# Mamba scan with a mixture bias on eight cores: the first chunk's prologue rebuilt, the statistics of the layer norm on VectorE, D*x on TensorE

## The chip, the cores and the metric

The kernel runs on the 8 cores of one Trainium2 chip, each with its own part of the work and no exchange between them. The metric is device time in microseconds (us) of the slowest core.

## The reference

The input x has 4 batches of 2048 tokens with 4096 features. All but the last line works on the normalized x.

```python
xn = layernorm(x)                      # over the 4096 features, eps 1e-5
# state space part: 16 states per feature
dt_in, B, C = split(xn @ x_proj_w.T)   # 128, 16 and 16 columns
dt = softplus(dt_in @ dt_proj_w.T + dt_proj_b)
h = exp(dt * A) * h + dt * B_t * xn_t  # for each token, A = -exp(A_log)
y = sum_n(h * C_t) + D * xn
# router part: 64 experts, the 8 with the largest softmax scores
w_dense = top8(softmax(xn @ router_w.T + router_bias))
ffn = xn * sum(w_dense) + w_dense @ expert_bias
out = x + y + ffn
```

## The kernel before, in words

Each core takes one batch and half of the features (DH = 2048), but normalizes and projects all 4096. The tokens go in four chunks of 512 (TB), a chunk in four token tiles of 128 (NTT = 4, tile r).

**Preparing a tile.** `sp_x` loads 128 tokens x 4096 features (2 MB) into one of two places of `xt`. Mean and variance follow, then `act_norm` normalizes in place on ScalarE (four parts). TensorE transposes 8 pieces of 512 (`pe_tr`) and multiplies them by the joined weights `wcat` (`pe_pj`, into `fpj`). The transposed piece is copied out of PSUM as bfloat16 (`xn16`) and, for this core's half of the features (pieces 0 to 3), in float32 into the staging tile `stg`, which `sp_spill` writes to DRAM (`xns`). `stg` has two halves, so piece 2 may be copied only once the spill of piece 0 has landed, piece 3 once that of piece 1 has. Behind the projection come the softmax (`dve_mx`, `act_sm`), the mean split into bfloat16 parts (`act_mean`), the expert weights (`dve_w`, `pe_wt`, `act_wt`) and the rows for B, C and w (`pe_xt2`, `act_xt2`, `sp_bc`, `sp_wr`).

**The main loop.** Chunk k is worked in 16 groups g (128 features each) of 8 steps j, two states per step: 512 steps q in all. A step is: `act_exp` (two exponentials, L713), `pe_b` (B times u by diagonal matrices in `bd`, L459), `dve_scan` (two scans, L848), `act_hst` (keeps the last state, not in the last chunk, L698), `pool_c` (times C, from `crep`, L935) and `pe_s` (sums the states into `acc`, L484). aE and hE have three buffers, hC five, `be` two. Once per group come `act_dt` and `act_ut` (softplus and transposed u), `pool_u` (u = dt * xn), `act_f` (w + D + ..., L684), `pool_f` (times xn, L942) and `dve_fin` (adds `acc`, L865); `sp_xn`, `sp_xp` load xn twice in two layouts, `sp_out` stores.

**What sets the order.** Every engine runs a fixed list. Beside the scans of chunk k the tiles of chunk k + 1 are prepared: `slots(q)` gives the four tiles with their phase, `ph` = step of the chunk minus 28 c for tile c. Before the change phases 0 to 7 are `act_stats` (sums and sums of squares of a quarter of a tile on ScalarE, L542), 8 is `act_chain`, 9 to 12 `act_norm`, 14 to 21 `act_ev`, 23 to 28 the projection's and the softmax's rest. In the last group of a chunk ScalarE also builds the diagonals of the next (`act_diag`). The last chunk prepares nothing.

**The prologue** prepares the four tiles of chunk 0 with nothing beside them. There VectorE makes the statistics (`dve_bn`, L788 and L791), and the two engines share the evacuation: ScalarE the even pieces (L585 to `xn16`, L590 to `stg`), VectorE the odd ones (L819, L824). Tile r + 2 is loaded when tile r has been transposed. VectorE's list has the statistics of tile r + 1 ahead of its first evacuation of tile r.

## Time and profile before

| | |
|---|---|
| median of 3 runs | 1735.88 us (1735.79 to 1738.35) |
| profiled execution: time, span | 1737.91 us, 1736.4 us |
| spans of the eight cores | 1723.7 to 1736.4 us |
| busy: TensorE (matmul), VectorE, ScalarE, GpSimd | 79%, 78%, 71%, 79% |
| chain that ended last | PE 29%, issue 20%, ACT 20%, DVE 15%, POOL 11%, DMA 4% |
| mean granted clock of TensorE | 0.957 of full speed (slowest core) |
| moved to and from HBM | 126.84 MB, 73 GB/s on average |

The profile is of one execution, on its slowest core. PE is TensorE, DVE VectorE, ACT ScalarE, POOL GpSimd, SP SyncE (which issues all DMAs); L848 is line 848 of the kernel. Idle time is put down to what ended it. Busy time of PE is of modelled, pipelined matmuls.

### The profile page before, as it was taken

Reading aid. Unit: us, or ns where it says so; the run is one execution under the profiler, and the core shown is the slowest. Engines: PE = TensorE matmul, PEld = TensorE weight load, DVE = VectorE, ACT = ScalarE, POOL = GpSimd, SP = SyncE. Lnnn points to the kernel's source line nnn. Section 1 sums busy time; section 2 is a strip of 40 time slices with the busy share of each in tenths; the row PEclk is TensorE's granted clock in tenths of the full one; section 3 lists DMA queues with packets and bytes.
Section 4 is the critical chain, followed back from the end, with each engine's and each line's share of the span. In section 5 each row is a group of like instructions: output and inputs, shape, how many; then the busy total and the mean of one; then the engine's idle time right before and its main releaser. Section 6 shows DMA issues by size and latency. Waiting matters only on the chain.

```text
span 1736.4 us, 49641 instructions; the slowest of 8 cores (1723.7 to 1736.4 us)
## 1 busy us (share of the span) xinstructions
...
## 2 busy tenths in 40 slices
...
GB/s 241 132 169 122 99 32 105 32 77 66 57 77 135 50 81 50 87 36 102 32 106 64 100 92 51 84 47 62 27 56 38 126 39 38 39 38 38 39 39 19
DMA packets 123601, 126.84 MB, mean 73 GB/s; under 512 B 75298, under 2 KB 108706, under 8 KB 120994
## 3 DMA queue, kind: packets, MB, share of 16 engines
...
q8 instruction: 148, 2.42, 0.6%
...
## 4 chain that ended last, share of the span: by engine, by line
PE 29%; issue 20%; ACT 20%; DVE 15%; POOL 11%; DMA 4%; DVEq 1%; ACTq 1%; SPq 0%; POOLq 0%
DVE ring L848 13%; PE be L459 10%; PE acc L484 9%; ACT ring L713 8%; POOL ring L935 6%; POOL us L922 4%; ACT bd L656 3%; DMA xt_sb<-x 3%; PE scr L383 3%; PE scr L432 2%; PE fpj L403 2%; ACT dump L542 2%; ACT xt_sb L572 1%; ACT dts L665 1%; ACT hst L698 1%
## 5 line engine op out<-in xcount | busy, mean ns | idle before, releaser
L848 DVE TENSOR_TENSOR_SCAN ring<-ring,hst,be 128x512 f32<-128x512 f32 x1024 | 1241.2, 1264 | 291.1 <-ACT ring L713 201.9
L935 POOL TENSOR_TENSOR ring<-ring,crep 128x1024 f32<-128x1024 f32 x512 | 1205.3, 2372 | 245.7 <-DVE ring L848 241.6
L459 PE MATMUL be<-bd,uts 64*128 64x128 f32 x8192 | 615.9, 291 | 116.0 <-DVE ring L848 114.1
L713 ACT ACTIVATE ring<-dts,a_neg 128x512 f32<-128x512 f32 x1024 | 671.7, 710 | 22.5 <-DVE ring L848 22.1
L459 PEld LDWEIGHTS be<-bd,uts 64*128 64x128 f32 x8192 | 521.2, 193 | 275.8 <-issue 275.0
L484 PE MATMUL acc<-ring,idf 64*64 64x256 f32 x8192 | 575.0, 397 | 9.8 <-POOL ring L935 9.7
L484 PEld LDWEIGHTS acc<-ring,idf 64*64 64x64 f32 x8192 | 271.1, 135 | 147.4 <-issue 39.6
L922 POOL TENSOR_TENSOR us<-dts,xnt 128x512 f32<-128x512 f32 x64 | 81.5, 1273 | 86.4 <-DMA xnt<-xns 86.4
L674 ACT ACTIVATE uts<-scr 128x512 f32<-128x512 f32 x64 | 38.1, 596 | 124.5 <-PE scr L432 124.5
L665 ACT ACTIVATE dts<-scr,bvec_sb 128x512 f32<-128x512 f32 x64 | 43.6, 681 | 94.2 <-PE scr L425 94.2
L585 ACT ACTIVATE xn<-scr 128x512 bf16<-128x512 f32 x96 | 57.3, 596 | 74.7 <-PE fpj L403 63.0
L432 PE MATMUL scr<-idf,us 128*128 128x128 f32 x256 | 42.5, 291 | 84.0 <-POOL us L922 84.0
L542 ACT ACTIVATE dump<-xt_sb 128x1024 bf16<-128x1024 f32 x96 | 100.3, 1044 | 0.2
L403 PE MATMUL fpj<-wcat,xn 128*128 128x224 bf16 x512 | 75.2, 272 | 26.5 <-DVE stg L824 18.2
L432 PEld LDWEIGHTS scr<-idf,us 128*128 128x128 f32 x256 | 28.1, 146 | 112.1 <-issue 112.1
L698 ACT ACTIVATE hst<-ring 128x2 f32<-128x2 f32 x384 | 74.6, 194 | 16.3 <-DVE ring L848 15.9
L383 PE MATMUL scr<-idf,xt_sb 128*128 128x128 f32 x384 | 62.3, 285 | 25.5 <-ACT dts L665 14.8
L942 POOL TENSOR_TENSOR f<-f,xnp 128x512 f32<-128x512 f32 x64 | 81.7, 1277 | 0.0
L572 ACT ACTIVATE xt_sb<-xt_sb,mom 128x1024 f32<-128x1024 f32 x64 | 77.5, 1229 | 2.5 <-DVE mom L883 2.5
L383 PEld LDWEIGHTS scr<-idf,xt_sb 128*128 128x128 f32 x384 | 40.2, 140 | 59.1 <-issue 59.1
L403 PEld LDWEIGHTS fpj<-wcat,xn 128*128 128x128 bf16 x512 | 48.6, 101 | 42.4 <-issue 39.4
L383 PE MATMUL be<-idf,xt_sb 128*128 128x128 f32 x128 | 26.8, 356 | 39.6 <-ACT xt_sb L572 39.6
...
## 6 DMA issues: line engine op xcount, KB each, us to landing
...
xns<-stg SPq DMA_DIRECT2D x128, 128.0 KB, 2.4
...
xnp<-xns SPq DMA_DIRECT2D x128, 128.0 KB, 3.2
out<-f SPq DMA_DIRECT2D x128, 128.0 KB, 2.5
...
```

The costliest lines, as they stand in the source:

```text
L383: ti = T.transpose(out[:, m * 128 : (m + 1) * 128], xt_of(r)[:, (4 * i + m) * 128 : (4 * i + m + 1) * 128], idf[:])
L403: mi = T.matmul(fpj[:, 0:224], half(xn16, i & 1)[:, m * 128 : (m + 1) * 128], wc3[:, dc, :], start=(dc == 0), stop=False, skip_group_check ...
L432: ti = T.transpose(scr[:, c * 128 : (c + 1) * 128], half(us, g & 1)[:, c * 128 : (c + 1) * 128], idf[:])
L459: mi = T.matmul(be[q & 1][:, h * 512 + c * 128 : h * 512 + (c + 1) * 128], half(uts, g & 1)[h * 64 : h * 64 + 64, c * 128 : (c + 1) * 128] ...
L484: mi = T.matmul(acc[h * 64 : h * 64 + 64, ch * 512 : ch * 512 + HT], idf[ch * 64 : ch * 64 + 64, ch * 64 : ch * 64 + 64], half(hC[q % 5], ...
L542: A.activation(dump[:], xt_of(r)[:, m * 1024 : (m + 1) * 1024], AF.Copy if p < 4 else AF.Square, bias=0.0, scale=1.0, accum_out=part[:, (r ...
L572: A.activation(x1, x1, AF.Identity, bias=mo(r, 6), scale=mo(r, 5)).then_inc(a_n, 1)
L698: A.activation(hst[:, dc * N + 2 * j : dc * N + 2 * j + 2], src, AF.Copy, bias=0.0, scale=1.0).then_inc(a_he, 1)
L713: A.activation(half(aE[q % 3], i), half(dts, g & 1), AF.Exp, bias=0.0, scale=a_neg[:, n : n + 1]).then_inc(a_ex, 1)
L848: V.tensor_tensor_scan(out, half(aE[q % 3], i), b, hst[:, n : n + 1], Op.mult, Op.add).then_inc(v_sc, 1)
L922: G.tensor_tensor(half(us, g & 1).rearrange("p (c h t) -> p h c t", c=NTT, h=2), half(dts, g & 1).rearrange("p (h c t) -> p h c t", c=NTT, ...
L935: G.tensor_tensor(hC[q % 5], hE[q % 3], crep[:, j * 1024 : (j + 1) * 1024], Op.mult).then_inc(g_c, 1)
```

## The change

- **Prologue, loads.** Tiles 2 and 3 of chunk 0 have places of their own: `bd` and the upper half of `crep`, which are free until the main loop. SyncE issues x0, the small vectors, the joined weights in four quarters, x1, x2, x3, then the two small weights, without a wait. GpSimd casts quarter by quarter.
- **Prologue, order.** The statistics of tile r + 1 stand behind VectorE's piece 3 of tile r (tile 1's behind piece 7 of tile 0); ScalarE's chain and normalizing of tile r + 1 between its pieces of tile r. A transpose waits for its quarter of the normalizing alone. Behind tile 3, dt goes ahead of the mean and w, `sp_xn(0)` ahead of the last rows, and VectorE builds six of the eight diagonals, the first ahead of the softmax weights.
- **Statistics.** In chunks 0 to 2 phases 0 to 7 are one bn_stats each on VectorE, behind the scans of the step; `act_stats` is gone, `act_chain` has four operations instead of eight and stands in phase 9, `act_norm` in 10 to 13.
- **D*x.** A new tile `idd` holds diagonal matrices with D (16 small operations on VectorE at the start). `pe_s` adds four matmuls of them with xn at the first step of a group. `act_f` is gone, and `pool_f` multiplies xn by w, read by a broadcast, straight away.

```diff
@@ -195,6 +187,11 @@
         return t[:, i * TB : (i + 1) * TB]
 
     def xt_of(r):
+
+        if r == 2:
+            return bd[:, 0:D]
+        if r == 3:
+            return crep[:, D : 2 * D]
         return xt[:, (r & 1) * D : (r & 1) * D + D]
...
     def sp_x(r):
-        if r >= 2:
-            if r - 2 < NTT:
-                SY.wait_ge(p_tr0, 8 * (r - 1))
+        if r >= NTT:
+            if r - NTT < 2:
+                SY.wait_ge(p_tr0, 8 * (r - NTT + 1))
             else:
                 SY.wait_ge(p_scr, filled(("tr", r - 2, 7)))
-        SY.dma_start(xt_of(r), d_x[r * 128 : (r + 1) * 128, :]).then_inc(l_x[r & 1], 16)
+        SY.dma_start(xt_of(r), d_x[r * 128 : (r + 1) * 128, :]).then_inc(l_x[r & 3], 16)
 
     def sp_spill(r, i):
...
-        SY.dma_start(ring[:, 0 : NDF * 224], d_wcat[:, :]).then_inc(l_w, 16)
-        sp_x(1)
+        for i in range(4):
+            SY.dma_start(ring[:, i * 1792 : (i + 1) * 1792],
+                         d_wcat[:, i * 1792 : (i + 1) * 1792]).then_inc(l_w[i], 16)
+        for r in range(1, NTT):
+            sp_x(r)
         SY.dma_start(crep[:, 0:DH], d_dtw[:, :]).then_inc(l_dw, 16)
         SY.dma_start(crep[0:NE, DH : 2 * DH], d_eb[:, :]).then_inc(l_dw, 16)
         for r in range(NTT):
             for i in range(4):
                 sp_spill(r, i)
-            sp_x(r + 2)
+            if r == 1:
+                sp_x(NTT)
             if r >= 1:
                 sp_bc(r - 1)
                 sp_wr(r - 1)
+        sp_xn(0)
         sp_bc(NTT - 1)
+        SY.wait_ge(g_w, 6)
+        SY.wait_ge(p_tr0, 8 * NTT)
+        sp_reload(0, 0)
         sp_wr(NTT - 1)
-        sp_xn(0)
-        SY.wait_ge(g_w, 3)
-        for j in range(NJ):
+        sp_reload(0, 1)
+        sp_xp(0)
+        sp_ws(0)
+        for j in range(2, NJ):
             sp_reload(0, j)
-            if j == 1:
-                sp_ws(0)
-                sp_xp(0)
         for q in range(NQ):
             g, j = divmod(q, NJ)
             if j == 0 and g + 1 < NG:
@@ -345,6 +350,8 @@
             for r, ph in slots(q):
                 if 16 <= ph < 20:
                     sp_spill(r, ph - 16)
+                if r == NTT and ph == 9:
+                    sp_x(r + 1)
                 if ph == 22 and r + 2 < NK * NTT:
                     sp_x(r + 2)
                 if ph == 27:
...
@@ -366,8 +373,7 @@
 
         if r < NTT:
             out = trb[i & 3]
-            if i == 0:
-                T.wait_ge(a_n, 4 * (r + 1))
+            T.wait_ge(a_n, 4 * r + i // 2 + 1)
             u = 8 * r + i - 4
...
@@ -474,10 +474,14 @@
+            T.wait_ge(l_xn[g & 1], 16 * (g // 2 + 1))
+            for ch in (0, 1):
+                for h in (0, 1):
+                    T.matmul(acc[h * 64 : h * 64 + 64, ch * 512 : ch * 512 + HT],
+                             idd[ch * 64 : ch * 64 + 64, dc * 64 : dc * 64 + 64],
+                             half(xnt, g & 1)[ch * 64 : ch * 64 + 64, h * HT : (h + 1) * HT],
+                             start=False, stop=False)
...
@@ -493,8 +497,9 @@
                     T.wait_ge(l_set, 64)
+                if r == 0 and i & 1:
+                    T.wait_ge(g_w, i // 2 + 1)
                 if i >= 1:
                     pe_pj(r, i - 1)
                 if r >= 1 and i == 2:
@@ -503,9 +508,9 @@
                     pe_wt(r - 1)
             pe_pj(r, 7)
         pe_xt2(NTT - 1)
+        T.wait_ge(g_w, 6)
+        pe_dt(0)
         pe_wt(NTT - 1)
-        T.wait_ge(g_w, 3)
-        pe_dt(0)
         pe_ut(0)
         T.wait_ge(v_ev0, 4 * NTT)
...
@@ -532,42 +537,19 @@
             pe_s(q)
 
 
-    def act_stats(r, p):
-
-        m = p & 3
-        if p == 0:
-            A.wait_ge(l_x[r & 1], 16 * (r // 2 + 1))
-        if r > NTT or p:
-            A.wait_ge(a_st, 14 * (r - NTT) + p)
-        A.activation(dump[:], xt_of(r)[:, m * 1024 : (m + 1) * 1024],
-                     AF.Copy if p < 4 else AF.Square, bias=0.0, scale=1.0,
-                     accum_out=part[:, (r & 1) * 8 + p : (r & 1) * 8 + p + 1]).then_inc(a_st, 1)
-
     def act_chain(r):
-        n0 = 14 * (r - NTT)
-        pt = part[:, (r & 1) * 8 : (r & 1) * 8 + 8]
-        A.wait_ge(a_st, n0 + 8)
-        A.activation(dump[:, 0:4], pt[:, 0:4], AF.Copy, bias=0.0, scale=-1.0 / D,
-                     accum_out=mo(r, 0)).then_inc(a_st, 1)
-        A.activation(dump[:, 4:8], pt[:, 4:8], AF.Copy, bias=0.0, scale=1.0 / D,
-                     accum_out=mo(r, 1)).then_inc(a_st, 1)
-        A.wait_ge(a_st, n0 + 10)
-        A.activation(mo(r, 2), mo(r, 0), AF.Square, bias=0.0, scale=1.0).then_inc(a_st, 1)
-        A.wait_ge(a_st, n0 + 11)
-        A.activation(mo(r, 3), mo(r, 2), AF.Identity, bias=mo(r, 1), scale=-1.0).then_inc(a_st, 1)
-        A.wait_ge(a_st, n0 + 12)
-        A.activation(mo(r, 4), mo(r, 3), AF.Ln, bias=eps_sb[:, 0:1], scale=1.0).then_inc(a_st, 1)
-        A.wait_ge(a_st, n0 + 13)
+
+        A.wait_ge(v_bn0, r + 1)
+        A.activation(mo(r, 4), mo(r, 1), AF.Ln, bias=eps_sb[:, 0:1], scale=1.0).then_inc(a_st, 1)
+        A.activation(mo(r, 3), mo(r, 0), AF.Copy, bias=0.0, scale=-1.0).then_inc(a_st, 1)
+        A.wait_ge(a_st, 3 * r + 1)
         A.activation(mo(r, 5), mo(r, 4), AF.Exp, bias=0.0, scale=-0.5).then_inc(a_st, 1)
-        A.wait_ge(a_st, n0 + 14)
-        A.activation(mo(r, 6), mo(r, 0), AF.Copy, bias=0.0, scale=mo(r, 5)).then_inc(a_e1, 1)
+        A.wait_ge(a_st, 3 * r + 3)
+        A.activation(mo(r, 6), mo(r, 3), AF.Copy, bias=0.0, scale=mo(r, 5)).then_inc(a_e1, 1)
 
     def act_norm(r, p):
         if p == 0:
-            if r < NTT:
-                A.wait_ge(v_nm0, r + 1)
-            else:
-                A.wait_ge(a_e1, r - NTT + 1)
+            A.wait_ge(a_e1, r + 1)
         x1 = xt_of(r)[:, p * 1024 : (p + 1) * 1024]
         A.activation(x1, x1, AF.Identity, bias=mo(r, 6), scale=mo(r, 5)).then_inc(a_n, 1)
...
@@ -673,29 +654,11 @@
-    def act_f(g):
-
-        k, dc = divmod(g, NDC)
-        if dc == 0:
-            A.wait_ge(l_ws[k & 1], 32 * (k // 2 + 1))
-        if g >= 2:
-            A.wait_ge(l_out[g & 1], 32 * (g // 2))
-        for ch in (0, 1):
-            ai = A.activation(half(f1, g & 1)[:, ch * HT : (ch + 1) * HT],
-                              wsb[:, (k & 1) * HT : (k & 1) * HT + HT], AF.Identity,
-                              bias=dvec[:, 2 * dc + ch : 2 * dc + ch + 1], scale=1.0)
-        ai.then_inc(a_f, 1)
-
...
+        for p in range(4):
+            act_norm(0, p)
         for r in range(NTT):
-            A.wait_ge(v_bn0, r + 1)
-            A.activation(mo(r, 4), mo(r, 1), AF.Ln, bias=eps_sb[:, 0:1], scale=1.0).then_inc(a_rs0, 1)
-            A.wait_ge(a_rs0, 2 * r + 1)
-            A.activation(mo(r, 5), mo(r, 4), AF.Exp, bias=0.0, scale=-0.5).then_inc(a_rs0, 1)
-            for p in range(4):
-                act_norm(r, p)
             if r >= 1:
                 act_xp(r - 1)
             act_ev(r, 0)
@@ -732,20 +692,29 @@
                 act_xt2(r - 1)
                 act_sm(r - 1)
                 act_mean(r - 1)
-            act_ev(r, 4)
-            act_ev(r, 6)
-            if r >= 1:
+            if r == 0:
+                act_ev(r, 4)
+                act_ev(r, 6)
+            if r + 1 < NTT:
+                act_chain(r + 1)
+                act_norm(r + 1, 0)
+                act_norm(r + 1, 1)
+            if r:
+                act_ev(r, 4)
+            if r + 1 < NTT:
+                act_norm(r + 1, 2)
+                act_norm(r + 1, 3)
+            if r:
+                act_ev(r, 6)
                 act_wt(r - 1)
         act_xp(NTT - 1)
         act_xt2(NTT - 1)
         act_sm(NTT - 1)
+        act_dt(0)
         act_mean(NTT - 1)
         act_wt(NTT - 1)
-        act_dt(0)
+        act_ut(0)
         A.wait_ge(a_xp, NTT)
-        act_diag(0, 0)
-        act_diag(0, 2)
-        act_ut(0)
         A.wait_ge(v_set, 2)
         A.wait_ge(v_ev0, 4 * NTT)
         for q in range(NQ):
@@ -756,19 +725,15 @@
                 act_diag(0, 6)
             if j == 2 and g + 1 < NG:
                 act_dt(g + 1)
-            if j == 4:
-                act_f(g)
             if j == 5 and g + 1 < NG:
                 act_ut(g + 1)
             if g % NDC == NDC - 1 and g + 1 < NG:
                 act_diag(g // NDC + 1, j)
             for r, ph in slots(q):
-                if 0 <= ph < 8:
-                    act_stats(r, ph)
-                if ph == 8:
+                if ph == 9:
                     act_chain(r)
-                if 9 <= ph < 13:
-                    act_norm(r, ph - 9)
+                if 10 <= ph < 14:
+                    act_norm(r, ph - 10)
                 if 14 <= ph < 22:
                     act_ev(r, ph - 14)
                 if ph == 23:
...
 
-    def dve_bn(r):
-
-        V.wait_ge(l_x[r & 1], 16 * (r // 2 + 1))
-        for m in range(8):
-            vi = V.bn_stats(bns[:, m * 6 : m * 6 + 6], xt_of(r)[:, m * 512 : (m + 1) * 512])
-        vi.then_inc(v_st0, 1)
-        V.wait_ge(v_st0, r + 1)
-        V.bn_aggr(mom[:, (r & 3) * 8 : (r & 3) * 8 + 2], bns[:]).then_inc(v_bn0, 1)
+    def dve_bn(r, m):
+
+        if m == 0:
+            V.wait_ge(l_x[r & 3], 16 * (r // 4 + 1))
+            if r:
+                V.wait_ge(v_bn0, r)
+        vi = V.bn_stats(bns[:, m * 6 : m * 6 + 6], xt_of(r)[:, m * 512 : (m + 1) * 512])
+        if m == 7:
+            vi.then_inc(v_st0, 1)
+            V.wait_ge(v_st0, r + 1)
...
@@ -875,37 +830,44 @@
-        dve_bn(0)
+        for m in range(8):
+            dve_bn(0, m)
         for r in range(NTT):
-            V.wait_ge(a_rs0, 2 * r + 2)
-            V.scalar_tensor_tensor(mo(r, 6), mo(r, 0), -1.0, mo(r, 5), Op.mult,
-                                   Op.mult).then_inc(v_nm0, 1)
-            if r + 1 < NTT:
-                dve_bn(r + 1)
             dve_ev(r, 1)
             if r >= 1:
                 dve_mx(r - 1)
             dve_ev(r, 3)
+            for m in range(8):
+                if r and r + 1 < NTT:
+                    dve_bn(r + 1, m)
             if r >= 1:
                 dve_w(r - 1)
             dve_ev(r, 5)
             dve_ev(r, 7)
+            for m in range(8):
+                if r == 0:
+                    dve_bn(1, m)
         dve_mx(NTT - 1)
-        for j in range(1, NJ, 2):
+        V.wait_ge(p_tr0, 8 * 3)
+        dve_diag(0)
+        dve_w(NTT - 1)
+        for j in VDIAG[1:]:
             dve_diag(j)
...
             dve_scan(q, 1)
-            if kind(q) == "Y":
-                dve_c(q, 0)
-                dve_c(q, 1)
             for r, ph in slots(q):
+                if 0 <= ph < 8:
+                    dve_bn(r, ph)
                 if ph == 24:
                     dve_mx(r)
                 if ph == 26:
...
@@ -937,14 +899,22 @@
 
     def pool_f(g):
 
-        G.wait_ge(a_f, g + 1)
+        k, dc = divmod(g, NDC)
+        if dc == 0:
+            G.wait_ge(l_ws[k & 1], 32 * (k // 2 + 1))
+        if g >= 2:
+            G.wait_ge(l_out[g & 1], 32 * (g // 2))
         G.wait_ge(l_xp[g & 1], 32 * (g // 2 + 1))
-        G.tensor_tensor(half(f1, g & 1), half(f1, g & 1), half(xnp, g & 1), Op.mult).then_inc(g_f, 1)
+        G.tensor_tensor(pair(half(f1, g & 1)),
+                        wsb[:, (k & 1) * HT : (k & 1) * HT + HT].unsqueeze(1).to_broadcast([128, 2, HT]),
+                        pair(half(xnp, g & 1)), Op.mult).then_inc(g_f, 1)
 
     def gpsimd_program():
         G.iota(idi[:], pattern=[[1, 128]], base=0, channel_multiplier=-1).then_inc(g_set, 1)
-        G.wait_ge(l_w, 16)
-        G.tensor_copy(wcat16[:], ring[:, 0 : NDF * 224]).then_inc(g_w, 1)
+        for i in range(4):
+            G.wait_ge(l_w[i], 16)
+            G.tensor_copy(wcat16[:, i * 1792 : (i + 1) * 1792],
+                          ring[:, i * 1792 : (i + 1) * 1792]).then_inc(g_w, 1)
         G.wait_ge(l_dw, 32)
         G.tensor_copy(dtw16[:], crep[:, 0:DH]).then_inc(g_w, 1)
```

The order moves at three places. SyncE at the start of the program (xt_sb, bd and crep take tiles of x; stg is the staging tile); before, then after:

```order
L315 DMA ring<-wcat 128x7168
L231 DMA xt_sb<-x 128x4096
L317 DMA crep<-dtw 128x2048
L318 DMA crep<-eb 64x2048
L243 DMA xns<-stg 128x4x64 x8
L231 DMA xt_sb<-x 128x4096
```

```order
L315 DMA ring<-wcat 128x1792 x4
L231 DMA xt_sb<-x 128x4096
L231 DMA bd<-x 128x4096
L231 DMA crep<-x 128x4096
L319 DMA crep<-dtw 128x2048
L320 DMA crep<-eb 64x2048
L243 DMA xns<-stg 128x4x64 x16
```

Two loads of 2 MB that stood behind spills now stand ahead of the first spill.

VectorE from the last operation of the prologue into the main loop; before, then after:

```order
L807 RECIPROCAL smx<-smx 128x1
L808 SCALAR_TENSOR_TENSOR e<-xpn,smx,e 128x64
L809 RECIPROCAL smx<-mom 128x1
L811 SCALAR_TENSOR_TENSOR wdt<-smx 128x1
L812 TENSOR_SCALAR wdt<-e,smx 128x64
L848 SCALAR_TENSOR_TENSOR ring<-ring,hst,be 128x512 x21
L865 TENSOR_TENSOR f<-acc,f 128x512
```

```order
L799 TENSOR_SCALAR bd<-id,bnat 128x64 x40
L813 SCALAR_TENSOR_TENSOR ring<-ring,hst,be 128x512 x2
L755 BN_STATS bns<-xt_sb 128x6
L813 SCALAR_TENSOR_TENSOR ring<-ring,hst,be 128x512 x2
L755 BN_STATS bns<-xt_sb 128x6
```

Behind each pair of scans (shown here as SCALAR_TENSOR_TENSOR) of a step in phases 0 to 7 stands one bn_stats.

ScalarE behind tile 3 of the prologue, from the softmax to the first exponentials; before, then after:

```order
L620 ACTIVATE smx<-smx 128x8
L628 ACTIVATE wdt<-mom 128x1
L629 ACTIVATE mh<-mom 128x1
L631 ACTIVATE wdt<-mh,wdt 128x1
L634 ACTIVATE mh<-wdt 128x1
L636 ACTIVATE wdt<-mh,wdt 128x1
L644 ACTIVATE wd<-scr 67x2x64
L646 ACTIVATE bc<-scr 1x128
L665 ACTIVATE dts<-scr,bvec_sb 128x512
L668 ACTIVATE dts<-dts 128x512
L656 ACTIVATE bd<-id,bnat 128x64 x16
L674 ACTIVATE uts<-scr 128x512
```

```order
L602 ACTIVATE smx<-smx 128x8
L646 ACTIVATE dts<-scr,bvec_sb 128x512
L649 ACTIVATE dts<-dts 128x512
L609 ACTIVATE wdt<-mom 128x1
L610 ACTIVATE mh<-mom 128x1
L612 ACTIVATE wdt<-mh,wdt 128x1
L615 ACTIVATE mh<-wdt 128x1
L617 ACTIVATE wdt<-mh,wdt 128x1
L625 ACTIVATE wd<-scr 67x2x64
L627 ACTIVATE bc<-scr 1x128
L655 ACTIVATE uts<-scr 128x512
```

The two operations of dt moved ahead of the five of the mean and the two of w, and sixteen of the diagonals are gone from here.

## Rows read from the trace of the kernel before

**Rows 1.** Busy time by window, chunks 1 and 3: length; PE, PEld, DVE, ACT, POOL busy; clock; DMA.

```profile
551.82:968.53 416.71, 340.41 (x4521) 235.37 (x4519) 333.46 (x300) 324.88 (x753) 339.64 (x161) 0.98 0.27 73
...
1382.98:1736.40 353.42, 304.66 (x4245) 207.26 (x4242) 313.44 (x273) 199.93 (x333) 338.60 (x160) 0.97 0.14 39
```

**Rows 2.** Groups of instructions: busy and mean, then idle before them and releasers.

```profile
L848 DVE TENSOR_TENSOR_SCAN ring<-ring,hst,be 128x512 f32<-128x512 f32 x1024 | 1241.2, 1264 | 291.1 <-ACT ring L713 201.9 <-PE be L459 49.5 <-POOL ring L935 35.5
...
L684 ACT ACTIVATE f<-wsb,dvec_sb 128x256 f32<-128x256 f32 x128 | 57.3, 495 | 0.0
```

**Rows 3.** Windows of chunk 1: steps 0-7, 8-13, 14-22, 84-91, 120-127.

```profile
551.82:575.05 23.23, 17.89 (x259) 12.02 (x256) 19.77 (x18) 21.61 (x46) 19.54 (x9) 1.00 0.28 86
575.05:593.41 18.36, 14.10 (x205) 9.80 (x201) 15.29 (x14) 16.70 (x37) 16.96 (x10) 1.00 0.17 45
593.41:623.20 29.79, 27.57 (x357) 19.66 (x353) 22.58 (x19) 21.59 (x45) 23.42 (x11) 1.00 0.36 95
...
825.36:848.83 23.47, 18.64 (x265) 12.77 (x265) 19.63 (x19) 19.74 (x43) 21.18 (x10) 1.00 0.17 46
...
941.15:968.53 27.38, 19.41 (x280) 13.45 (x277) 20.07 (x18) 27.29 (x90) 23.04 (x13) 1.00 0.66 139
```

**Rows 4.** Timeline of ScalarE in chunk 1: last statistics, first and last of the chain.

```profile
572.89 1.04 ACT L542 ACTIVATE dump<-xt_sb 128x1024 bf16<-128x1024 f32 x1
...
575.24 0.19 ACT L550 ACTIVATE dump<-part 128x4 bf16<-128x4 f32 x1
...
577.17 0.29 ACT L563 ACTIVATE mom<-mom 128x1 f32<-128x1 f32 x1
```

**Rows 5.** Timeline of the prologue: start, duration, what; idle before it and releaser.

```profile
25.51 6.16 POOL L947 CAST wcat<-ring 128x7168 bf16<-128x7168 f32 x1 [23.20 <-DMA ring<-wcat]
...
31.97 4.85 DVE L788 BATCH_NORM_STATS2 bns<-xt_sb 128x6 f32<-128x512 f32 x8 [9.38 <-DMA xt_sb<-x]
...
37.43 1.89 POOL L949 CAST dtw<-crep 128x2048 bf16<-128x2048 f32 x1 [5.76 <-DMA crep<-eb]
...
38.19 0.60 ACT L590 ACTIVATE stg<-be 128x512 f32<-128x512 f32 x1 [3.65 <-DMA xns<-stg]
...
47.46 0.43 PE L406 MATMUL fpj<-rb_row,ones 1*128 1x64 f32 x2
...
70.91 4.63 ACT L572 ACTIVATE xt_sb<-xt_sb,mom 128x1024 f32<-128x1024 f32 x4 [0.36 <-DVE mom L883]
...
79.69 4.84 DVE L788 BATCH_NORM_STATS2 bns<-xt_sb 128x6 f32<-128x512 f32 x8 [8.88 <-DMA xt_sb<-x]
...
99.59 1.94 PE L383 MATMUL be<-idf,xt_sb 128*128 128x128 f32 x8 [4.01 <-ACT xt_sb L572]
...
101.32 0.59 ACT L590 ACTIVATE stg<-be 128x512 f32<-128x512 f32 x1
...
104.79 0.60 ACT L590 ACTIVATE stg<-be 128x512 f32<-128x512 f32 x1 [0.22 <-DMA xns<-stg]
...
111.59 0.43 PE L406 MATMUL fpj<-rb_row,ones 1*128 1x64 f32 x2
```

**Rows 6.** Two lines of VectorE: least, median and most ns of one; first and last start.

```profile
L811 DVE SCALAR_TENSOR_TENSOR wdt<-smx x16: 219/2112/2133, 66.7 to 1327.6; 128x1 f32<-128x1 f32 x16
...
L798 DVE MAX8 smx<-xpn x16: 199/202/228, 62.4 to 1318.2; 128x8 f32<-128x64 f32 x16
```

**Rows 7.** Timeline of TensorE and of ScalarE in chunk 1, a transpose stretch.

```profile
601.16 1.09 PE L484 MATMUL acc<-ring,idf 64*64 64x256 f32 x16
...
614.62 0.60 ACT L585 ACTIVATE xn<-scr 128x512 bf16<-128x512 f32 x1 [0.38 <-PE fpj L403]
```

**Rows 8.** The same timeline, the tail up to the first scan.

```profile
122.02 0.34 SPq L290 DMA_DIRECT2D xnt<-xns  x1
...
127.57 1.26 POOL L922 TENSOR_TENSOR us<-dts,xnt 128x512 f32<-128x512 f32 x1 [86.42 <-DMA xnt<-xns]
...
133.20 2.45 DVE L848 TENSOR_TENSOR_SCAN ring<-ring,hst,be 128x512 f32<-128x512 f32 x2 [13.59 <-PE be L459]
```

109 lines of the change are left out of this document (42 added, 67 removed).

## The prediction

> **What bounds the kernel now.** I read the windows first, one per stage, and in each compared every engine's busy time with the length. The rows show two regimes. In the last chunk GpSimd is busy 338.60 us of 353.42: it is the bound there [rows 1]. In a chunk that also prepares the next one (the second, 416.71 us) nobody is: TensorE 340, VectorE 333, ScalarE 325 and GpSimd 340 us. The 64 us by which such a chunk is longer are gaps, and three chunks have them. The groups name the gap: VectorE's scan (1.264 us alone, 1.21 us in a row: 1241.2 us over 1024) waited 201.9 us in all for the exponentials of ScalarE [rows 2]. So I cut the second chunk by what its preparation of a token tile does (four tiles, 28 steps apart). The rows show statistics (steps 0 to 7 of a tile), chain and normalizing (8 to 13), transposes and their evacuation (14 to 22), and the last group, where ScalarE builds the diagonals [rows 3]. Last I read the timeline of the prologue, up to the first scan.
>
> **The change, part by part.**
>
> 1. Statistics on VectorE. ScalarE loses 96 sums of 1.04 us with their accumulator reads; VectorE gets 96 bn_stats and 12 aggregations. What that frees is little: with statistics, ScalarE makes a step in 575.24 - 572.89 = 2.35 us [rows 4], and VectorE's two scans take 2.42 (2 x 1.21) anyway. What it costs: eight bn_stats in a row take 4.84 us [rows 5], 0.605 each, plus 0.47 for the aggregation and its wait: 5.3 us per tile. The four stretches last 96.6 us together now with VectorE busy 19.6 to 19.9 in each [rows 3]. I take them as VectorE-bound afterwards: 4 x (19.75 + 5.3) = 100.2, **+3.6 us** per chunk. Bounds: -3 if scans and statistics pack tighter than busy time says, and +21 (4 x 5.3) if today's gaps stay beside the new work.
>
> In the loop GpSimd runs nearly all the time, and the rows show that this matters for some VectorE operations: a one-column scalar_tensor_tensor takes 0.22 us in the prologue and 2.11 us (median) in the loop, while MAX8, with one tensor input, takes 0.20 in both [rows 6]. bn_stats reads one tensor; the nearest row is MAX8, so I take 0.605 us. The Trainium skill ("SBUF — State Buffer", section Who interferes with whom) says the same of the kind of operation: with at most one SBUF input, outside the two-port modes, VectorE does not contend with GpSimd. By it the 0.605 stands; by the other row each could wait about 1.9 us more, which is a rival below.
>
> 2. The chain. It goes from eight ScalarE operations with two accumulator reads (575.24 to 577.4, 2.14 us [rows 4]) to four, about 1.0 by the same rows. With part 3 it works in steps 8 to 13, where ScalarE is busy 16.70 of 18.36 us [rows 3].
>
> 3. The row w + D leaves ScalarE: two operations of 0.495 us, 0.80 in a row, once per group of eight steps [rows 2]. All four stretches 8 to 13 of a chunk (71.3 us together, 18.4 the longer kind, 17.2 the shorter) hold one. 1.14 + 0.80 = 1.9 us each could go, but GpSimd is busy 16.96 in the longer kind [rows 3], so at most 1.4; I take 1.2: **-4.8 us** per chunk. In the transpose stretches ScalarE waits for TensorE right behind this operation (0.38 us [rows 7]), so half a microsecond each at most, taken as 0.4: **-1.6**. Two more lie in the softmax steps, 0.5 each: **-1.0**. In the last group ScalarE is busy 27.29 of 27.38 us [rows 3]: **-0.9**. In group 14 and in all of the last chunk ScalarE has slack: nothing. GpSimd now reads w by a broadcast in the multiplication it made anyway, at the same size: nothing, and if it were slower by 0.1 us, 6 us over 64 groups.
>
> 4. D*x on TensorE: four matmuls per group, half of the eight that take 1.09 us [rows 7], so 0.55 us x 64 = 35 us of work. In the transpose stretches TensorE is busy 27.57 of 29.79 us [rows 3], so there it counts, once per tile: 4 x 0.5 = **+2.0** per chunk. Elsewhere TensorE has 10% or more free, or waits for GpSimd at that very point.
>
> Per chunk: 3.6 - 4.8 - 1.6 - 1.0 - 0.9 + 2.0 = -2.7 us; three chunks **-8.1 us**.
>
> 5. The prologue. Loads at once help the tiles and hurt the first one. SyncE's transfers land in the order of issue: weights 25.51, x1 31.97, the small weights 37.43, and the first spill, issued at 29.8, only at 38.19, when ScalarE's second copy to the staging tile may go on [rows 5]. Two more tiles (2 MB each, 31.97 - 25.51 = 6.5 us each) now stand ahead of that spill: it lands near 51 us. From there tile 0 took 9.7 us (38.19 to 47.9 [rows 5]); I take 8, since VectorE's spill no longer comes late: tile 0 ends at 59 instead of 47.9. (The Trainium skill, "DMA: Bandwidth & Descriptors", section Queues, rings and completion order, has descriptors consumed in ring order on each engine; it speaks against loading everything first, and the trace agrees at 38.19.) The quarters of the weights save nothing here: the cast stood ready at 31.7, far ahead of 51.
> Tile 1: bn_stats 5.3, chain 1.0, normalizing 4.63 [rows 5] end at 70; evacuations 1.8, a spill and its landing 2.9 (101.9 to 104.79 [rows 5]), two copies 2.2, bn_stats of tile 2 5.3, chain 1.0, normalizing 4.63, the last evacuations and projections 2.8: 90.7. Tile 2 repeats this from its evacuations on: 112. Tile 3 has nothing to prepare beside it: 12.4 us, as now from 99.6 to 112.0 [rows 5]: 124. Each wait for x (8.88 us at tile 3 [rows 5]) is gone, but the normalizing and statistics now stand in line with the evacuations.
> The tail gets shorter. Now 21.2 us pass from 112.0 to the first scan: the diagonals stand ahead of the softmax weights on VectorE, and the load of xnt is issued at 122.02 behind the last w, lands at 127.5, and the scan follows 5.6 us after the product starts [rows 8]. In the new order xnt is issued some 0.9 us behind the tile's end, and dt goes ahead of the mean: 0.9 + 5.4 + 5.6 = 11.9, less if xnt lands in the usual 3.4; I take 11.5. First scan at 124 + 11.5 = 135.5: **+2.3 us**, bounds -10 and +9 (each of three tiles by 2 us, the release of the spill by 3).
>
> Sum: -8.1 + 2.3 = -5.8. The profiled execution took 1737.91 us (span 1736.4): 1732.1 for it. The median of the three runs is 1735.88, 2 us lower, so **1730 us**. A measurement of this kernel can tell 0.2%, 3.5 us, from no change.
>
> **The rivals.**
>
> *A. ScalarE's load was the whole gap* (chance 0.17). For it: 201.9 us of waits for the exponentials. Against: ScalarE's gaps before them are waits for TensorE and GpSimd. It gives all sixteen w + D (12.8) and four chains (4.6) per chunk and no loss in the statistics: -17 x 3 = -52, 1684 at its end; half of it, some 1706, is likelier.
>
> *B. The statistics are paid in full* (0.17; slower). Place: steps 0 to 7 of a tile. If today's gaps there (3.5 to 5.9 us a stretch [rows 3]) come from the path scan, GpSimd, TensorE, ScalarE and not from ScalarE's load, they stay, and 5.3 us are added to each: +21.2 instead of +3.6, 3 x (21.2 - 6.3) + 2.3 = +47, 1783; half of it 1755. It decides from a stretch of 25.7 us on average (24.15 now): then the 6.3 us gained elsewhere in a chunk are gone.
>
> *C. The spills do not wait for the loads* (0.10). Then tile 0 ends 12 us earlier and all behind it: 1718.
>
> *D. The prologue is 8 us longer* (0.06) because a tile's cycle grows by 2 us: 1736, no change.
>
> *E. bn_stats waits for GpSimd* like the one-column operation [rows 6] (0.02): 96 x 1.9 = +180, 1910.
>
> **How the numbers follow.** Forecast 0.48, own range 1722 to 1738; A 0.17, B 0.17, C 0.10, D 0.06, E 0.02. The range 1704 to 1745 holds the forecast, C, D, the likelier half of A and the start of B. Faster by over 0.2%: 0.38 of the forecast, A, C: 0.65. Within: 0.08 and most of D: 0.13. Slower: 0.02, B, E and the rest: 0.22.
>
> **What would show it.** Windows of the second chunk: the statistics stretches at 25 us with VectorE busy throughout, those behind them near 16.6 and the chunk at 414. In the prologue: ScalarE's second copy to the staging tile near 51 us, tile 0 done near 59, bn_stats of tiles 2 and 3 without a wait for a load, the first scan near 135. A first scan before 125, a chunk under 405 or over 420, or bn_stats over 0.7 us in the loop would make this wrong.

## The result: 31 us slower, and the profile after

The changed kernel takes 1767.07 us (median of 4 runs, 1764.21 to 1767.9), the kernel before 1735.84 us beside it (1735.12 to 1738.35): ratio 1.0174, 95% interval 1.0157 to 1.0192. The forecast was 1730 us in a range of 1704 to 1745, so it missed in sign and in range. The profiled execution spans 1766.3 us on its slowest core.

To see where the 31 us arise, I read the start of every step's first scan from both traces, on all eight cores, and take medians over the cores. (Rows 1 to 8 show core 5 alone.) "First scan" ends the prologue; the first three chunks also prepare the next one.

| us | first scan | chunk 0 | chunk 1 | chunk 2 | last chunk |
|---|---|---|---|---|---|
| before | 129.7 | 415.7 | 415.6 | 414.3 | 353.0 |
| changed | 139.3 | 424.8 | 423.0 | 422.6 | 351.4 |
| difference | +9.6 | +9.1 | +7.4 | +8.3 | -1.6 |

The windows of the changed kernel's slowest core, first chunk 1 as in [rows 1], then four stretches of it as in [rows 3] (steps 0 to 7, 8 to 13, 14 to 22, 120 to 127); the columns are those of before:

```profile
568.68:991.79 423.11, 350.46 (x4649) 241.96 (x4647) 352.12 (x337) 278.38 (x637) 339.73 (x161) 0.96 0.27 71
...
568.68:593.55 24.87, 19.27 (x281) 13.21 (x279) 24.59 (x26) 14.13 (x31) 21.17 (x11) 1.00 0.25 70
593.55:612.23 18.68, 14.63 (x207) 9.79 (x206) 15.09 (x14) 14.17 (x27) 16.47 (x8) 1.00 0.20 45
612.23:646.46 34.23, 29.69 (x357) 21.09 (x359) 22.53 (x20) 20.68 (x43) 22.21 (x12) 0.90 0.30 83
...
964.71:991.79 27.08, 19.84 (x288) 13.77 (x286) 20.08 (x19) 26.65 (x88) 22.98 (x13) 1.00 0.60 148
```

ScalarE is relieved as the change says: 278.38 us busy in the chunk instead of 324.88. The chunk is longer all the same, so rival A (ScalarE's load was the whole gap) is out. The statistics stretch is 24.87 us with VectorE busy 24.59, as forecast. The surprise is the third stretch: steps 14 to 22 of a tile, in which TensorE transposes and ScalarE evacuates, take 34.23 us where they took 29.79, with no more work on ScalarE or VectorE, and TensorE's granted clock is 0.90 instead of 1.00.

The timeline of ScalarE, SyncE and TensorE inside that stretch (start, duration; in brackets the idle time before and its releaser):

```profile
618.58 0.59 ACT L572 ACTIVATE stg<-scr 128x512 f32<-128x512 f32 x1
...
621.17 0.60 ACT L567 ACTIVATE xn<-scr 128x512 bf16<-128x512 f32 x1 [0.69 <-PE fpj L408]
624.50 0.60 ACT L572 ACTIVATE stg<-scr 128x512 f32<-128x512 f32 x1 [2.73 <-DMA xns<-stg]
...
618.50 1.27 SPq L297 DMA_DIRECT2D xnp<-xns  x2
619.86 6.21 SPq L243 DMA_DIRECT2D xns<-stg  x6
...
617.16 1.26 POOL L908 TENSOR_TENSOR f<-wsb,xnp 128x512 f32<-128x512 f32 x1
...
621.00 1.16 PE L459 MATMUL be<-bd,uts 64*128 64x128 f32 x16
...
625.24 0.38 PE L430 MATMUL scr<-xp,dtw 128*128 128x512 bf16 x1 [2.05 <-ACT stg L572]
...
628.89 2.08 PE L459 MATMUL be<-bd,uts 64*128 64x128 f32 x16
```

Piece 1 of the tile is in the staging tile `stg` by 616, but its spill is issued only at 619.86, because SyncE's list has the load of `xnp` ahead of it, and that load waits for GpSimd's product `pool_f` (called F from here on), which ends at 618.42, 1.26 us after its start. ScalarE's copy of piece 3 goes into the same place of `stg` and waits 2.73 us for the spill to land. TensorE, whose next transposes need that evacuation, stands idle for 2.05 us, and the clock granted in 626 to 640 us is 0.77 on average; the same sixteen matmuls go from 1.16 to 2.08 us, 1.8 times as long, as at the lower of the clock's two levels (1.2 instead of 2.4 GHz). The kernel before had this wait too; in the same tile of its slowest core it is only 0.43 us long:

```profile
604.36 0.60 ACT L590 ACTIVATE stg<-scr 128x512 f32<-128x512 f32 x1 [0.43 <-DMA xns<-stg]
```

In the prologue the same wait is longer still (ScalarE, tile 0):

```profile
30.83 0.60 ACT L567 ACTIVATE xn<-be 128x512 bf16<-128x512 f32 x1 [2.06 <-PE be L388]
51.67 0.60 ACT L572 ACTIVATE stg<-be 128x512 f32<-128x512 f32 x1 [20.25 <-DMA xns<-stg]
```

### The profile page after: what moved, and what is told of

Read it like the earlier page. It is cut to its first block, busy times and chain, and to the rows that moved or that the text cites. A ratio compares the mean times of both kernels' runs of the same rounds, so it can differ in the third digit from the quotient of the medians.

```text
span 1766.3 us, 50497 instructions; the slowest of 8 cores (1751.6 to 1766.3 us)
## 1 busy us (share of the span) xinstructions
PE 1414.5 (80%) x18576; PEld 981.7 (56%) x18576; DVE 1424.2 (81%) x1441; ACT 1077.1 (61%) x2346; POOL 1367.7 (77%) x651
## 3 DMA queue, kind: packets, MB, share of 16 engines
q1 hardware_dynamic: 123794, 123.66, 25.7%
## 4 chain that ended last, share of the span: by engine, by line
PE 29%; ACT 20%; DVE 19%; issue 18%; POOL 8%; DMA 4%; SPq 1%; DVEq 1%; ACTq 0%; POOLq 0%
DVE ring L813 15%; ACT ring L676 10%; PE be L459 10%; PE acc L488 9%; POOL ring L897 4%; POOL us L884 3%; DMA xns<-stg 3%; ACT xt_sb L554 3%; PE scr L388 3%; PE fpj L408 2%; PE scr L437 2%; ACT bd L637 2%; DVE bns L755 2%; DVE f L820 1%; ACT dts L646 1%
## 5 line engine op out<-in xcount | busy, mean ns | idle before, releaser
L488 PEld LDWEIGHTS acc<-ring,idf 64*64 64x64 f32 x8192 | 276.6, 135 | 140.4 <-issue 22.1
L408 PE MATMUL fpj<-wcat,xn 128*128 128x224 bf16 x512 | 79.6, 284 | 49.3 <-ACT stg L572 29.5
L388 PE MATMUL scr<-idf,xt_sb 128*128 128x128 f32 x384 | 64.6, 292 | 25.3 <-ACT dts L646 14.6
L908 POOL TENSOR_TENSOR f<-wsb,xnp 128x512 f32<-128x512 f32 x64 | 81.7, 1277 | 0.0
L755 DVE BATCH_NORM_STATS2 bns<-xt_sb 128x6 f32<-128x512 f32 x112 | 74.0, 672 | 0.0
L554 ACT ACTIVATE xt_sb<-xt_sb,mom 128x1024 f32<-128x1024 f32 x56 | 68.3, 1230 | 0.2
L637 ACT ACTIVATE bd<-id,bnat 128x64 f32<-128x64 f32 x208 | 52.4, 343 | 0.0
## 6 DMA issues: line engine op xcount, KB each, us to landing
ring<-wcat SPq DMA_DIRECT2D x4, 896.0 KB, 15.7
```

The source lines that it names most:

```text
L388: ti = T.transpose(out[:, m * 128 : (m + 1) * 128], xt_of(r)[:, (4 * i + m) * 128 : (4 * i + m + 1) * 128], idf[:])
L408: mi = T.matmul(fpj[:, 0:224], half(xn16, i & 1)[:, m * 128 : (m + 1) * 128], wc3[:, dc, :], start=(dc == 0), stop=False, skip_group_check ...
L488: mi = T.matmul(acc[h * 64 : h * 64 + 64, ch * 512 : ch * 512 + HT], idf[ch * 64 : ch * 64 + 64, ch * 64 : ch * 64 + 64], half(hC[q % 5], ...
L554: A.activation(x1, x1, AF.Identity, bias=mo(r, 6), scale=mo(r, 5)).then_inc(a_n, 1)
L637: ai = A.activation(diag_of(j, c).rearrange("p (t n) -> p n t", n=2)[:, i, :], id64[:], AF.Copy, bias=0.0, scale=bnat[:, col : col + 1])
L755: vi = V.bn_stats(bns[:, m * 6 : m * 6 + 6], xt_of(r)[:, m * 512 : (m + 1) * 512])
```

## The experiments

Four theories stood at the start. **S**: the wait for the staging tile's spill is the cost, in both places. **N**: the normalisations, moved from steps 9 to 12 to 10 to 13, meet the work on dt and u of step 13. **C**: TensorE's clock falls by itself. **D**: the D matmuls cost more than their time. Ratios are to the kernel before, with 95% intervals.

**1. The normalisations back in steps 9 to 12** of the changed kernel.

```diff
-                if ph == 9:
+                if ph == 8:
                     act_chain(r)
-                if 10 <= ph < 14:
-                    act_norm(r, ph - 10)
+                if 9 <= ph < 13:
+                    act_norm(r, ph - 9)
```

> The changed kernel with one edit: the statistics' chain stands in step 8 and the four normalisations in steps 9 to 12, where the kernel before had them (the change has 9 and 10 to 13, so that a normalisation and the dt bunch meet in step 13). The loop lost about 24 us over three chunks and the prologue 7.7. Theory N (the normalisation in step 13 delays the evacuations behind it, and the late spills then cost 5 us in group 2 of a chunk): the loop gets at least 15 of the 24 us back, 1742 to 1752 us. Theory S (the wait for the staging tile's spill, whatever the order), theory C (TensorE's clock) and theory D (the D matmuls): within 4 us of the changed kernel, 1763 to 1771 us.

Measured: 1752.85 us, ratio 1.0096 (1.0074 to 1.0119). Half of the loop's loss is back (chunks 417.6, 419.4, 420.6). The order matters, but run 8 shows that it does so only while the spill is waited for. F starts 0.98 us ahead of step 16's scan here, as before (0.96 ahead), and 0.16 us behind it in the changed kernel (medians over the 24 tiles 0), so SyncE reaches the spill 1.1 us earlier. This run also speaks on the clock. Two tiles of the same kernel and core, ScalarE first, then the windows around the wait:

```profile
196.81 0.60 ACT L572 ACTIVATE stg<-scr 128x512 f32<-128x512 f32 x1 [0.80 <-DMA xns<-stg]
...
614.08 0.60 ACT L572 ACTIVATE stg<-scr 128x512 f32<-128x512 f32 x1 [2.20 <-DMA xns<-stg]
...
194.00:202.00 8.00, 6.00 (x80) 4.43 (x77) 5.50 (x5) 5.89 (x13) 5.09 (x4) 1.00 0.59 131
...
610.00:620.00 10.00, 6.59 (x68) 5.20 (x65) 5.50 (x5) 5.66 (x12) 5.67 (x3) 0.83 0.49 114
```

Behind a wait of 0.80 us the clock stayed at 1.00 and steps 14 to 23 took 33.7 us; behind 2.20 us it was 0.83 and they took 36.5. So 1.4 us more of waiting came with 2.8 us more of time. Two tiles alone could be chance; all 48 stretches 14 to 22 of tiles 0 and 2 (8 cores, 3 chunks) say the same, with the wait added up in each and its length compared with the kernel of the same loop and four places:

| per stretch, mean | wait for the spill | longer by | clock below 1.00 |
|---|---|---|---|
| before (against run 10) | 0.77 us | 0.80 us | 4 of 48 |
| run 1 (against run 8) | 1.19 us | 1.93 us | 18 of 48 |
| changed (against run 5) | 2.17 us | 3.71 us | 39 of 48 |

Where the clock stayed up, a wait cost about itself; in the changed kernel the loss was 1.7 times the wait. The length of the wait alone does not decide: in the changed kernel waits of 1.4 us stand beside a clock of 1.00 (stretch of 30.2 us) and of 0.95 (31.7 us).

**2. The statistics alone** in the kernel before: bn_stats in steps 0 to 7, the short chain, normalisations in 10 to 13.

```diff
+                if 0 <= ph < 8:
+                    dve_bn1(r, ph)
...
-                if 0 <= ph < 8:
-                    act_stats(r, ph)
-                if ph == 8:
+                if ph == 9:
                     act_chain(r)
-                if 9 <= ph < 13:
-                    act_norm(r, ph - 9)
+                if 10 <= ph < 14:
+                    act_norm(r, ph - 10)
```

> The kernel before with one part of the change alone, in the loop: bn_stats and bn_aggr on VectorE in steps 0 to 7, the short chain in step 9, the normalisations in steps 10 to 13; ScalarE's F stays, the prologue stays. My prediction's terms for it are -4.7 us a chunk, some 1722 us. Theories N and S (the statistics' move is what lengthens group 2): slower by 5 to 8 us a chunk, 1750 to 1760 us. Theory D (the D matmuls and the lost ScalarE step): 1720 to 1732 us.

Measured: 1753.52 us, ratio 1.0097 (1.0076 to 1.0119). With neither D*x nor the new prologue, the chunks are 3.5, 6.5 and 6.8 us longer than before (419.2, 422.1, 421.1). Theory D falls for the loop, and so does my own term, which had them shorter.

**3. D*x alone** in the kernel before.

```diff
+            T.wait_ge(l_xn[g & 1], 16 * (g // 2 + 1))
+            for ch in (0, 1):
+                for h in (0, 1):
+                    T.matmul(acc[h * 64 : h * 64 + 64, ch * 512 : ch * 512 + HT],
+                             idd[ch * 64 : ch * 64 + 64, dc * 64 : dc * 64 + 64],
+                             half(xnt, g & 1)[ch * 64 : ch * 64 + 64, h * HT : (h + 1) * HT],
+                             start=False, stop=False)
...
-            if j == 4:
-                act_f(g)
```

> The kernel before with one part of the change alone: D*x as four matmuls into each accumulator, ScalarE's F gone, GpSimd's product from the broadcast gate; statistics, order of steps and prologue as before. My prediction's terms are +2.0 us a chunk for the matmuls and -3.4 for F's two activations, 1731 us. Theory D: slower by 5 to 8 us a chunk, 1750 to 1760 us. Theories N and S: 1728 to 1738 us.

Measured: 1734.9 us, ratio 0.9987 (0.9977 to 0.9998): 2 us off, and D is out. My terms had given it 1731 us; the chunks are 415.9, 414.0 and 413.8 us.

**4. The prologue alone**: the changed kernel with ScalarE's statistics, chain, order and `act_f` in the loop as before.

> The change's prologue alone; in the loop ScalarE's statistics, its long chain in step 8, normalisations in 9 to 12 and its F, as before. The first scan of the changed kernel started 7.7 us later. If that is the prologue's whole price and nothing of it is given back, 1743 to 1746 us, and the chunks take what they took before (418.6, 416.7, 414.5 us). My prediction's term was +2.3, 1738 us. If the new order of loads (four places, weights in quarters) also costs in the loop, over 1748 us.

Measured: 1748.48 us, ratio 1.0068 (1.0046 to 1.0089). First scan 138.1 (+8.4), chunk 0 at 420.6 (+4.9), the others as before. Of the 4.9 us, 2.4 are step 5 (6.62 us, 4.19 before), where GpSimd waits for the second group's `xnt`. Most of the other half lies in steps 73 to 75, which are steps 17 to 19 of tile 2, and it is the spill again: there ScalarE waits 1.6 us for it (0.6 before), and steps 14 to 22 of the tile take 32.8 us (29.9 before; medians over the cores). F stands where it stood, so something else delayed this spill. The parts add up to 0.97 - 0.13 + 0.68 = 1.52%, against 1.74% (1.57 to 1.92) for all together.

**5. Four places in the staging tile** of the changed kernel.

```diff
-    stg = sb("stg", [128, 2 * TB])
+    stg = sb("stg", [128, 4 * TB])
...
-            u = (4 * r + i) // 2
-            if u:
-                A.wait_ge(l_sp[i & 1], 32 * u)
-            ai = A.activation(half(stg, i & 1), src[:], AF.Copy, bias=0.0, scale=1.0)
+            if r:
+                A.wait_ge(l_sp[i], 32 * r)
+            ai = A.activation(half(stg, i), src[:], AF.Copy, bias=0.0, scale=1.0)
```

> The changed kernel with four places of the staging tile instead of two, each with its own semaphore: a copy into a place waits for the spill of one tile of tokens earlier, no longer for that of two bunches earlier. Theory S (the wait for the spill's landing is what costs, in the prologue 20.25 us on tile 0 and in the loop in steps 17 to 19 of tiles 0 and 2 of a chunk): the first scan comes 15 to 18 us earlier, the chunks get 2 to 4 us each back, 1738 to 1748 us. Theory C (the TensorE clock falls by itself) and theory N alone (the normalisation's place): the loop stays at 423 us a chunk, and only the prologue's gain remains, about 1750 us. If the prologue's wait hides another one behind it (loads of the weights or of x), 1760 us or more.

Measured: 1716.93 us, ratio 0.9906 (0.9891 to 0.992): 50 us under the changed kernel by the medians, 47 by the two ratios. First scan 115.1, chunks 418.6, 413.1, 414.6. ScalarE's longest wait for a spill in the prologue of the slowest core is now this one (VectorE's is 2.31 us, in the same tile 1):

```profile
50.50 0.60 ACT L571 ACTIVATE stg<-be 128x512 f32<-128x512 f32 x1 [0.54 <-DMA xns<-stg]
```

and chunk 1 with its steps 14 to 22 reads:

```profile
537.35:950.72 413.37, 343.35 (x4633) 239.28 (x4647) 351.81 (x336) 278.81 (x637) 339.60 (x161) 0.98 0.28 73
580.91:610.06 29.15, 26.86 (x356) 19.46 (x359) 22.52 (x20) 20.71 (x43) 22.27 (x12) 1.00 0.36 98
```

29.15 us instead of 34.23, and the clock back at 1.00 without anything done for it: it had fallen because of the wait, so theory C falls.

**6. The spills first** in SyncE's list, two places as in the change.

```diff
             g, j = divmod(q, NJ)
+            for r, ph in slots(q):
+                if 16 <= ph < 20:
+                    sp_spill(r, ph - 16)
             if j == 0 and g + 1 < NG:
                 sp_xn(g + 1)
...
-                if 16 <= ph < 20:
-                    sp_spill(r, ph - 16)
```

> The changed kernel with SyncE's list in the loop in another order: in a step the spill stands ahead of the loads of xnt and xnp, so the spill of bunch 1 no longer waits behind the load of xnp for GpSimd's product (in the changed kernel that product starts 0.16 us behind the scan of step 16, 1.1 us later than before, and the spill of bunch 1 is issued 2.9 us behind it instead of 1.8). Theory Q (this queue is what makes the spill late): steps 17 to 19 of tiles 0 and 2 get their 3.3 us back in each of six tiles, 15 to 20 us, 1748 to 1752 us. Theory N or C: within 4 us of 1767 us.

Measured: 1736.92 us, ratio 1.0015 (1.0005 to 1.0025), 30 us under the changed kernel (28 by the ratios) by the order of one list. Steps 17 to 19 of tiles 0 and 2 are 11.0 us (14.4 changed, 11.1 before), the chunks 414.0, 413.1, 414.4. It gained more than the 20 us I gave it: chunk 0's step 5 fell as well (3.54 us, 6.68 changed), which is not explained; it differs from core to core in both kernels, 2.9 to 8.3 us here and 3.1 to 9.1 us there. SyncE's timeline for the same tile (compare the order with the one above):

```profile
603.50 0.91 SPq L243 DMA_DIRECT2D xns<-stg  x2
605.94 1.26 SPq L297 DMA_DIRECT2D xnp<-xns  x2
607.29 4.27 SPq L243 DMA_DIRECT2D xns<-stg  x4
```

**7. The loads of x for tiles 2 and 3 behind the first spills**, two places.

```diff
-        for r in range(1, NTT):
-            sp_x(r)
+        sp_x(1)
...
                 sp_spill(r, i)
+                if r == 0 and i == 1:
+                    sp_x(2)
+                    sp_x(3)
```

> The changed kernel with the loads of x for tiles 2 and 3 issued behind tile 0's first two spills instead of ahead of them. The 4 MB of the two loads take some 14 us at the 295 GB/s that the stretch 30 to 51 us moves. Theory P (a spill lands only when all the loads issued before it have): tile 0's wait of 20.25 us becomes 6 to 9 us and the first scan comes 8 to 13 us earlier, 1754 to 1759 us. If the spill's landing hangs on the sharing of the engines, not on the order of issue, under 4 us, 1763 us or more.

Measured: 1748.54 us, ratio 1.0087 (1.0072 to 1.0103). ScalarE on core 0, beside 51.67 [20.25] of the changed kernel:

```profile
38.07 0.60 ACT L574 ACTIVATE stg<-be 128x512 f32<-128x512 f32 x1 [6.77 <-DMA xns<-stg]
```

The 13.6 us by which the spill lands earlier are the two loads that no longer stand ahead of it, and the first scan came 14.8 us earlier (124.5), more than the 8 to 13 us expected. The small urgent store had waited for the loads issued before it. The Trainium skill ("DMA: Bandwidth & Descriptors", section Queues, rings and completion order) has descriptors consumed in ring order on each DMA engine. The trace agrees: issued at 28.7 us in both kernels, the spill was released at 38.07 instead of 51.67.

**8. Four places and the normalisations in 9 to 12.**

> The changed kernel with both edits: four staging places, and the chain in step 8 with the normalisations in 9 to 12. If the two are one cause seen twice (the late spill), 3 us at most under the kernel with four places alone in the loop; if the normalisation in step 13 costs by itself (that step took 5.07 us, 3.14 before), 1 us per tile 0 and 2 more, 1730 to 1738 us. Either way it should be no slower than the kernel before: 1725 to 1738 us.

Measured: 1717.72 us, ratio 0.991 (0.9895 to 0.9925), the same as with four places alone. Step 13 of tile 0 does fall (5.04 to 3.91 us), but step 14 takes most of it back (2.37 to 3.19): theory N has no cost of its own in the time.

**9. All waits out**: four places, spills first, x of tiles 2 and 3 later, and the second group's `xnt` loaded ahead of the last six reloads of C.

> The changed kernel with four staging places, spills ahead of the loads of xnt and xnp in SyncE's list, the loads of x for tiles 2 and 3 behind tile 0's first two spills, and the load of the second group's xnt ahead of the last six reloads of C (in the kernel with four places GpSimd's first product of the second group waited 5.2 us for that load, and step 5 of the first chunk took 8.44 us). If the waits are separate: first scan near 110 us (115.1 with four places alone), chunks at 413 us each, last chunk 351.5, so 1700 to 1710 us. If with four places the order of the loads no longer matters in the prologue, the first scan stays at 115 us and 1709 to 1715 us result.

Measured: 1712.45 us, ratio 0.9869 (0.9854 to 0.9884). Step 5 of chunk 0 fell from 8.44 to 2.94 us and chunk 0 to 414.2; the first scan stayed at 115.2 where 110 had been expected if the waits were separate. Tile 1 then waits 3.51 us for its spill, behind the loads that were moved:

```profile
56.30 0.60 ACT L575 ACTIVATE stg<-be 128x512 f32<-128x512 f32 x1 [3.51 <-DMA xns<-stg]
```

**10. The kernel before with four places**, nothing else.

> The kernel before with four staging places and nothing else. If the wait for the spill is a cost that the change brought in, the kernel before gains little: its own waits are 3.7 and 2 us in the prologue and 0.4 us in a loop tile, 1727 to 1733 us. If the two places cost the kernel before as much as the changed one, below 1722 us, and then the change itself would be worth nothing with the wait out of the way.

Measured: 1728.96 us, ratio 0.9964 (0.995 to 0.9978). First scan 128.9, chunks 414.2, 413.6, 412.8: the old kernel lost 6 us to this wait (1734.91 us beside it).

**11. Statistics alone, with four places.**

> The kernel before with the statistics on VectorE in the loop (as in the run with the statistics alone, 1753.5 us) and four staging places. Theory S: all of that run's loss comes from the wait, so the loop falls to what my terms gave it, 2 to 5 us a chunk under the kernel before with four places: 1716 to 1726 us. If the statistics on VectorE cost something by themselves in steps 0 to 7 that nothing gives back, it stays above the kernel before with four places, 1732 us or more.

Measured: 1726.17 us, ratio 0.995 (0.9933 to 0.9966). Against 1753.52 with two places: the wait was worth 27 us there (26 by the ratios), and without it the statistics' move is 2.8 us under run 10, within what the two intervals leave open.

**12. Run 9 with the loop's part of the change undone**: only the new prologue stays of the change.

> The kernel of the run with all waits out, with the loop's part of the change undone: ScalarE's statistics, its long chain in step 8, its normalisations in 9 to 12 and its F, as in the kernel before; the new prologue, the four staging places and the order of the loads stay. It prices statistics and D*x in the loop with the spill's wait gone. My prediction's terms gave them -8.1 us in all: this kernel would take 1720 to 1721 us against 1712.5. By the chunk lengths of the runs so far (413.6 us with the change's loop, 413.6 us with the loop before and four places; last chunk 351.5 against 353.1) they are worth 1 to 3 us, 1713 to 1716 us.

Measured: 1711.93 us, ratio 0.9853 (0.9837 to 0.987), no different from run 9 by the intervals, and below the 1713 to 1716 expected. No gain of statistics on VectorE and D*x on TensorE can be seen in the loop once the waits are gone. Of the 24 us against the kernel before, some 14 are the prologue (first scan 115.9), with the staging places and the order of the transfers that make it pay; some 6 are the first three chunks (414.0, 412.5, 413.0), which run 10 gained by the staging places alone. Run 12 and run 9 beat both kernels, by 1.3 to 1.5% the one before.

## Why the prediction was wrong, by its own steps

The three chunks were to lose 8.1 us and gained 24.8; the first scan was to come 2.3 us later and came 9.6 later. Of the 33 us missed in the chunks, 24 are the wait for the spill, which no term of the sum held (run 5 takes it out, and the three chunks then add up to 0.7 us over before). The other 9 are gains that did not come.

The stretches by the same medians, the four tiles of a chunk added up, mean of the first three chunks. The last column compares two kernels without the spill's wait, run 9 against run 10 (with the old prologue and loop).

| us per chunk | before | changed | difference | forecast | run 9 - run 10 |
|---|---|---|---|---|---|
| steps 0 to 7 | 96.1 | 101.2 | +5.1 | +3.6 | +3.2 |
| steps 8 to 13 | 71.4 | 69.4 | -2.0 | -4.8 | -1.9 |
| steps 14 to 22 | 121.0 | 126.0 | +5.0 | -1.6 + 2.0 = +0.4 | -1.0 |
| softmax steps and last two groups | 126.2 | 126.4 | +0.2 | -1.9 | -0.5 |

**Step 1, statistics.** Right in mechanism: VectorE fills the stretch (24.59 of 24.87 us), which costs 3.2 us more per chunk with the waits out (3.6 forecast) and 5.1 in the changed kernel, 0.8 of it the longer step 5 of chunk 0. The bn_stats are not slowed like the one-column operation of [rows 6]. One operation lasts least, median and most, in ns, in the kernel before (all in the prologue, GpSimd all but idle) and in the changed kernel (96 of the 112 in the loop):

```profile
L788 DVE BATCH_NORM_STATS2 bns<-xt_sb x32: 672/676/695, 16.3 to 83.9; 128x6 f32<-128x512 f32 x32
...
L755 DVE BATCH_NORM_STATS2 bns<-xt_sb x112: 658/672/691, 16.7 to 1296.4; 128x6 f32<-128x512 f32 x112
```

The 0.605 us of the prediction is the spacing of eight in a row, which overlap a little; in the loop the next scan starts 0.58 us after a bn_stats. Rival E is out; so is rival B, whose point of decision was a stretch of 25.7 us: it is 101.2 / 4 = 25.3. The time lay in B's range by another mechanism.

**Steps 2 and 3, chain and w + D, steps 8 to 13.** Sized too high, -2.0 for -4.8. Tiles 1 and 3 gave 1.2 us each, as forecast. Tiles 0 and 2 gave nothing: there `act_ut` and the fourth normalisation both fall into step 13 (3.14 to 5.07 us in tile 0). What came, came with the short chain: run 2 has 69.4 us in these steps, run 3, with `act_f` gone and the chain as before, 71.2. I had taken all four tiles for alike; the eight-step groups and the 28-step tiles meet differently in tiles 0 and 2 than in 1 and 3.

**Step 3, the transpose stretches: the step that failed in the loop.** It measured +5.0 us per chunk where steps 3 and 4 together had +0.4. I gave -1.6 us with "ScalarE waits for TensorE right behind this operation" and went by engine loads and TensorE's queue. Not priced was SyncE's list: load of `xnp` behind F, spill behind that load, staging copy behind the spill. The steps ahead became shorter for the scans (14 and 15 of tile 0: 5.77 us to 5.17) but not for GpSimd, whose product with C takes 2.37 us a step, so F slipped 1.1 us behind the scan; the wait grew from 0.43 to 2.73 us in the tile shown, and the clock added to it. Runs 5 and 6 take the wait away in two unlike ways and both bring the stretch back; run 1 shortens it and gives half. That it is this slip in F which brings the wait is shown by run 1 only in part: with F back in place the copy still came 4.1 us after the issue of the spill's first half, against 3.5 in the kernel before and 4.3 in the changed one (medians over tiles 0 and 2), and run 4 has a longer wait with F never moved. Why the spill lands later there stays open.

**The softmax steps and the last group.** The -1.0 and -0.9 of step 3 did not come: +0.2 us, and -0.5 with the waits out.

**Step 4, D*x.** Right in size: in the transposes run 3 shows +0.6 us per chunk with `act_f` gone, for 2.0 - 1.6 = +0.4. The two terms were measured only together.

**Step 5, the prologue.** The way was right nearly to the end: copy released at 51.67 (51 forecast), tile 0 done at 59.7 (59), tile 1 at 91.6 (90.7), tile 2 at 113.9 (112), tail 11.3 us (11.5). Tile 3 took 15.7 us instead of 12.4, at a granted clock of 0.69 and with another 1.45 us for a spill; first scan at 140.9 on that core, 135.5 forecast. By the medians the step missed by 7.3 us, and about half of that is the base: core 5, whose rows I used, is the last of the eight at the first scan (133.2; the others 127.7 to 131.2), 3.5 us behind the median of 129.7. On core 5 the change costs 4.3 us, in the median 9.6. What the step also lacked is the judgement of its own finding: a spill that lands at 51 us is a 20 us hole, and four staging places would have closed it. Run 5 shows its price: first scan 24.2 us earlier than in the changed kernel.

The rivals C and D: the spills do wait for the loads (run 7), and D's 8 us did come (9.6 by the medians), though tile 1 took the time that I had given it (31.9 us for 31.7) and tile 3 the 3 us too many.
